# Loops of an attention block begun one place on, folded bias columns, and one mask operation for both axes

**Trace summary.** How to read it: one execution, slowest core, us unless ns; L and a number is a source line. 1 busy time by engine, 2 the same in 40 slices (tenths; PEclk the granted TensorE clock), 3 DMA queues, 4 the chain that set the end, 5 groups by cost and what they waited for, 6 DMA issues and landing times.

```text
span 233.1 us, 7968 instructions
## 1 busy us (share of the span) xinstructions
PE 215.6 (93%) x3210; PEld 188.9 (81%) x3210; DVE 168.0 (72%) x460; ACT 116.1 (50%) x291; POOL 68.3 (29%) x96
## 2 busy tenths in 40 slices
PE   7899899996999999999999999999999999769984
PEld 6557778885789988998899888988898889658862
DVE  5794587559826797579857994699469945886673
ACT  2453525265362838274736563665457454823441
POOL 6400160045112460446044514442424341202100
PEclk9999769999799999999999999999999999999999
DMA  6972101240012401250025002410231023200002
GB/s 231 324 181 60 44 3 22 51 111 3 3 28 51 148 0 21 51 154 0 14 51 157 2 7 52 124 42 1 52 104 68 0 47 72 68 3 0 0 3 90
DMA packets 16398, 14.24 MB, mean 61 GB/s; under 512 B 3712, under 2 KB 15872, under 8 KB 16384
## 3 DMA queue, kind: packets, MB, share of 16 engines
q1 hardware_dynamic: 15120, 12.40, 20.0%
q10 hardware_dynamic: 1264, 1.64, 2.1%
HBM read 7.74 MB, written 2.10 MB: 42 GB/s over the span
## 4 chain that ended last, share of the span: by engine, by line
PE 58%; DVE 17%; issue 13%; POOL 5%; ACT 3%; DVEq 1%; POOLq 0%; ACTq 0%
PE bank L923 18%; PE tiled L923 11%; DVE kv L631 7%; PE tiled L987 7%; PE tiled L1027 6%; POOL rstd L304 3%; PE bank L1180 2%; PE tiled L1180 2%; PE tiled L1010 2%; DVE x L730 2%; ACT xn L372 2%; DVE xn_hi L623 2%; PE bank L930 2%; PE bank L1080 1%; POOL xt_lo L295 1%
## 5 line engine op out<-in xcount | busy, mean ns | idle before, releaser
L404 ACT ACTIVATE o_hi<-o_turned 128x256 fp32r<-128x256 f32 x30 | 12.9, 523 | 31.2 <-DVE o_turned L639 31.2
L304 POOL TENSOR_TENSOR rstd<-var_eps,minus_half 128x4 f32<-128x4 f32 (+1 forms) x10 | 9.3, 930 | 59.7 <-DVE var_eps L607 59.7
L385 ACT ACTIVATE q<-tiled 128x512 f32<-128x512 f32 x16 | 9.6, 598 | 34.4 <-PE tiled L987 32.2
L392 ACT ACTIVATE kv<-tiled,head_scale 128x256 f32<-128x256 f32 x64 | 24.4, 511 | 3.4 <-PE tiled L1010 3.4
L295 POOL TENSOR_TENSOR xt_lo<-xn,xn_hi 128x256 fp32r<-128x256 f32 x14 | 18.4, 1339 | 24.9 <-DVE xn_hi L616 24.9
L1027 PE MATMUL tiled<-kv,q 64*32 64x128 f32 x1024 | 18.0, 283 | 4.9 <-issue 2.7
L639 DVE STREAM_TRANSPOSE o_turned<-tiled 128x512 f32<-128x512 f32 x32 | 20.2, 685 | 2.0 <-PE tiled L1027 2.0
L631 DVE TENSOR_TENSOR kv<-tiled,block_mask 128x512 f32<-128x512 f32 x32 | 19.9, 677 | 2.2 <-PE tiled L1010 2.2
L1027 PEld LDWEIGHTS tiled<-kv,q 64*32 64x32 f32 x1024 | 15.5, 110 | 7.3 <-issue 7.1
L381 ACT ACTIVATE k_v<-bank 128x512 f32<-128x512 f32 x24 | 13.9, 601 | 11.1 <-PE bank L923 8.4
L372 ACT ACTIVATE xn<-bank,nbias,rstd 128x256 f32<-128x256 f32 x30 | 14.6, 564 | 8.4 <-DVE nbias L612 8.4
(11 more groups left out here) (270 smaller groups left out, 663.4 us busy)
## 6 DMA issues: line engine op xcount, KB each, us to landing
v_wide<-k_v SPq DMA_DIRECT2D x122, 32.0 KB, 2.0
x_res<-in_x_dram SPq DMA_DIRECT2D x8, 256.0 KB, 3.3
x_in<-in_x_dram SPq DMA_DIRECT2D x8, 256.0 KB, 2.8
out_dram<-y_out SPq DMA_DIRECT2D x7, 256.0 KB, 2.6
wqkv_in<-in_L_conv_w_qkv_dram SPq DMA_DIRECT2D x2, 384.0 KB, 5.9
wqkv_in<-in_L_conv_w_qkv_dram ACTq DMA_DIRECT2D x2, 384.0 KB, 7.0
wout_in<-in_L_conv_w_out_dram SPq DMA_DIRECT2D x8, 64.0 KB, 4.4
wl<-in_L_conv_Wq_dram SPq DMA_DIRECT2D x1, 256.0 KB, 3.5
```

Of the source, the lines that this page charges most:

```text
L304: pool.tensor_tensor(rstd[:, ks, :], var_eps[:, ks, :], minus_half[:, ks, :], ALU.pow).then_inc(rstd_ready, 1)
L392: last = act.activation(kv[axis][:, 1, :, :, :, head // 2, own].rearrange("p t c s e -> p (t c s) e"), tiled[:, axis, 1, :].rearrange("p ( ...
```

**Old kernel.**

| what | value |
|---|---|
| median time | 234.25 us |
| profiled execution, its own time | 235.34 us |
| its span in the trace | 233.1 us |
| TensorE matmul busy in the span | 215.6 us (93%) |
| VectorE / ScalarE / GpSimd busy | 72% / 50% / 29% |
| one turn of the loop, 106.70 to 130.70 us (queries to queries) | 24.00 us, TensorE busy 23.46 us |
| TensorE's matmul that begins the group variance of image 0 (L941) | at 7.11 us |
| first `queries` (L1027) | at 30.59 us |

**Reference program.**

```python
def reference(x, w_qkv0, w_out0, w_qkv1, w_out1, Wq, bq, Wk, bk, Wv, bv, Wo, bo, sigma):
    # block 1: linear attention (no softmax), 16 heads of 16 channels, along columns and along rows
    def _self_attention(x, w_qkv, w_out, heads):
        q, k, v = jnp.split(x @ w_qkv, 3, axis=-1)              # then split into heads
        dots = jnp.einsum('bhie,bhje->bhij', q, k) * d ** (-0.5)
        out = jnp.einsum('bhij,bhje->bhie', dots, v)            # heads joined again
        return out @ w_out
    x = x + attention_over_h(_gn(x)) + attention_over_w(_gn(x))
    # block 2: softmax attention with a distance penalty, rows and columns
    y = _gn(x)
    q, k, v = y @ Wq.T + bq, y @ Wk.T + bk, y @ Wv.T + bv
    r_attn = softmax(einsum('bhwd,bhkd->bhwk', q, k) - gw * dist(w))
    c_attn = softmax(einsum('bhwd,bgwd->bwhg', q, k) - gw * dist(h))
    out = einsum('bhwk,bhkd->bhwd', r_attn, v) + einsum('bwhg,bgwd->bhwd', c_attn, v)
    return x + out @ Wo.T + bo
```

**Change tried.** The loop bodies of TensorE, VectorE and ScalarE are begun at another place. On TensorE a turn now begins with `queries(b)` and ends with `key_value(b + 1)`, `project_t(b)` and `project_values(b)`, which stood at the start of the next turn. On VectorE `mask_kv(b + 1)` stands at the end of the turn, behind `split_x1(b)`, and `final_sum(b - 1)` moves from before `split_x1` to behind the mask. The order on TensorE inside a steady turn stays as it was; after the loop there is only `queries(LAST)` and what follows it.

The products of both axes lie side by side in one buffer. `mask_kv` waits for both axes and covers them with two VectorE operations of 1024 columns (four of 512 before) and four ScalarE operations of 512 (eight of 256 before).

The bias bk is loaded as column 257 of the key weights, by a DMA that TensorE's wait in front of the first group variance now counts. G and its bias column come from the same matmuls, and the other column and the scalar from two matmuls of 257 columns; the matmuls of one column go. VectorE takes the diagonal out by a product with the identity and a reduction.

```diff
@@ loads, SyncE
-            sp.dma_start(wl1[:, 3, :, :], wo.rearrange("(c p) n -> p c n", p=P)).then_inc(l1_loaded, 16)
-            for i, vector in enumerate((bq, bk, bv)):
+            sp.dma_start(wk_in[:, :, DIM], bk.rearrange("(c p) -> p c", p=P), allow_slow_non_contiguous=True).then_inc(qk_loaded, 16)
+            sp.dma_start(wl1[:, 2, :, :], wo.rearrange("(c p) n -> p c n", p=P)).then_inc(l1_loaded, 16)
+            for i, vector in enumerate((bq, bv)):
@@ ScalarE
-            def mask_kv(b, axis):
-                act.wait_ge(kv_ready, 2 * b + 2 - axis)
+            def mask_kv(b):
+                act.wait_ge(kv_ready, 2 * b + 2)
                 for head in range(FOUR // HEAD):
                     own = slice(head % 2 * HEAD, (head % 2 + 1) * HEAD)
-                    last = act.activation(kv[axis][:, 1, :, :, :, head // 2, own].rearrange("p t c s e -> p (t c s) e"),
-                                          tiled[:, axis, 1, :].rearrange("p (a e) -> p a e", e=PAIR)[:, :, own], ACT.Copy,
-                                          scale=head_scale[:, head:head + 1])
+                    last = act.activation(kv[:, 1, :, :, :, :, head // 2, own].rearrange("p x t c s e -> p (x t c s) e"),
+                                          tiled[:, 1, :, :].rearrange("p x n -> p (x n)").rearrange("p (a e) -> p a e", e=PAIR)[:, :, own],
+                                          ACT.Copy, scale=head_scale[:, head:head + 1])
@@ VectorE
-            def mask_kv(b, axis):
-                dve.wait_ge(kv_ready, 2 * b + 2 - axis)
+            def mask_kv(b):
+                dve.wait_ge(kv_ready, 2 * b + 2)
                 for pair in range(2):
-                    last = dve.tensor_tensor(kv[axis][:, 0, :, :, :, pair, :].rearrange("p t c s e -> p (t c s) e"),
+                    last = dve.tensor_tensor(kv[:, 0, :, :, :, :, pair, :].rearrange("p x t c s e -> p (x t c s) e"),
...
             def batch(b, has_prev):
                 if has_prev:
-                    mask_kv(b, 1)
-                    mask_kv(b, 0)
                     split_x(b + 1)
...
                 coefficients(b + 2, BOTH)
-                if has_prev:
-                    final_sum(b - 1)
                 split_x1(b)
                 if not has_prev:
                     low_values_weights()
+                mask_kv(b + 1)
+                if has_prev:
+                    final_sum(b - 1)
...
                 dve.wait_ge(fold_ready, 2)
-                const(dve.tensor_copy(r_col[:, :], fold_bank[:, DIM:DIM + CC]))
-                dve.tensor_copy(c1[:, :], fold_bank[:, DIM + CC:DIM + 2 * CC]).then_inc(bias_step, 1)
-                dve.tensor_copy(s0[:, :], fold_bank[:, DIM + 2 * CC:DIM + 2 * CC + 1]).then_inc(bias_step, 1)
+                dve.tensor_copy(s0[:, :], column_bank[:, DIM:DIM + 1]).then_inc(bias_step, 1)
+                const(dve.tensor_tensor(scratch[:, :, 0:P], column_bank[:, 0:DIM].rearrange("p (c n) -> p c n", c=CC),
+                                        ident[:, :].unsqueeze(1).broadcast_to([P, CC, P]), ALU.mult))
+                dve.tensor_reduce(c1[:, :], scratch[:, :, 0:P], AX.X, ALU.add).then_inc(bias_step, 1)
@@ VectorE, in front of the loop and behind it
             statistics(1, ONLY_X, moments_of(0, 1))
-            mask_kv(0, 1)
             spread(1, ONLY_X)
-            mask_kv(0, 0)
+            mask_kv(0)
...
-            mask_kv(LAST, 1)
-            mask_kv(LAST, 0)
             low_t(LAST - 1)
@@ TensorE
             def batch(b, has_prev):
-                if has_prev:
-                    key_value(b, 1)
-                    key_value(b, 0)
-                    project_t(b - 1)
-                    project_values(b - 1, 0)
-                    project_values(b - 1, 1)
                 queries(b)
...
+                key_value(b + 1, 1)
+                key_value(b + 1, 0)
+                project_t(b)
+                project_values(b, 0)
+                project_values(b, 1)
@@ TensorE, in front of the loop and behind it
             keep_busy(1)
-            pe.wait_ge(qk_loaded, 2 * 16)
+            pe.wait_ge(qk_loaded, 3 * 16)
             group_variance(0, ONLY_X)
...
             key_value(0, 1)
             group_mean(1, ONLY_X)
-            pe.wait_ge(bias_step, 2)
-            pe.wait_ge(wot_done, 1)
-            fold_columns(0, 0, 1)
+            fold_columns()
+            key_value(0, 0)
             group_variance(1, ONLY_X)
-            key_value(0, 0)
-            fold_columns(1, 1, 0)
-            fold_scalar()
             fold_row()
             batch(0, False)
             with pe.Fori(1, LAST) as b:
                 batch(b, True)
 
-            key_value(LAST, 1)
-            key_value(LAST, 0)
-            project_t(LAST - 1)
-            project_values(LAST - 1, 0)
-            project_values(LAST - 1, 1)
             queries(LAST)
```

More of the change, by code:

```diff
@@ L57, in build @@
         wout_lo = sb("wout_lo", [P, 2, CC, DIM], FP32R)
-        wl1 = sb("wl1", [P, 4, CC, DIM])
+        wl1 = sb("wl1", [P, 3, CC, DIM])
+        wk_in = sb("wk_in", [P, CC, DIM + 1])
         wo_t = sb("wo_t", [P, CC, DIM])
@@ L63, in build @@
         wvo_lo = sb("wvo_lo", [P, CC, WIDE], FP32R)
-        bias_in = sb("bias_in", [P, 3, CC])
+        bias_in = sb("bias_in", [P, 2, CC])
         bq_rep = sb("bq_rep", [P, CC, P])
@@ L109, in build @@
         q = sb("q", [P, 2, CC, TOKENS])
-        kv = [sb(f"kv{axis}", [P, HALVES, TT, CC, NEAR, 2, PAIR]) for axis in range(2)]
+        kv = sb("kv", [P, HALVES, 2, TT, CC, NEAR, 2, PAIR])
         o_turned = sb("o_turned", [P, 2, GROUPS, TURN])
@@ L141, in build @@
         t_bank, vp_banks, s_bank, at_bank, pv_bank = bank[1], [bank[0], bank[6]], bank[7], bank[7], bank[7]
-        fold_bank = bank[7]
+        fold_bank, g_bank, column_bank = bank[7], [bank[7], bank[4]], bank[6]
         last_x_bank, last_t_bank, last_vp_banks = [bank[6], bank[3]], [bank[0], bank[2]], [bank[6], bank[7]]
@@ L429, in batch @@
                 if has_prev:
-                    mask_kv(b, 1)
-                    mask_kv(b, 0)
+                    mask_kv(b)
                     high_t(b - 1)
@@ L450, in batch @@
                 if not has_prev:
-                    high_fold(wvo_hi, 3)
+                    high_values_weights()
             def high_q(axis):
@@ L480, in high_out, with high_g, high_values_weights @@
                                wout_in[:, :, :, :].rearrange("p a c n -> p (a c n)"), ACT.Copy).then_inc(w_hi_done, 1)
-            def high_fold(dst, step, src=fold_bank):
-                act.wait_ge(fold_ready, step)
-                act.activation(dst[:, :, 0:DIM], src[:, :].rearrange("p (c n) -> p c n", c=CC), ACT.Copy).then_inc(fold_hi_done, 1)
+            def high_g():
+                act.wait_ge(fold_ready, 1)
+                for c in range(CC):
+                    last = act.activation(g_hi[:, c, :], g_bank[c][:, 0:DIM], ACT.Copy)
+                last.then_inc(fold_hi_done, 1)
+            def high_values_weights():
+                act.wait_ge(fold_ready, 3)
+                act.activation(wvo_hi[:, :, 0:DIM], fold_bank[:, :].rearrange("p (c n) -> p c n", c=CC), ACT.Copy).then_inc(fold_hi_done, 1)
             normalise_first()
@@ L493, in _ @@
             take_kv(0, 1)
-            high_fold(g_hi, 1)
+            high_g()
             place_first()
@@ L512, in _ @@
                 batch(b, True)
-            mask_kv(LAST, 1)
-            mask_kv(LAST, 0)
+            mask_kv(LAST)
             high_t(LAST - 1)
@@ L756, in low_out, with low_g @@
                                   wout_hi[:, :, :, :].rearrange("p a c n -> p (a c n)").bitcast(FP32), ALU.subtract).then_inc(w_split, 1)
[L758 to L761, removed]
+            def low_g():
+                dve.wait_ge(fold_hi_done, 1)
+                for c in range(CC):
+                    dve.tensor_copy(r_col[:, c:c + 1], g_bank[c][:, DIM:DIM + 1])
+                    last = dve.tensor_tensor(g_lo[:, c, :], g_bank[c][:, 0:DIM], g_hi[:, c, :].bitcast(FP32), ALU.subtract)
+                last.then_inc(fold_split, 1)
             def take_wo():
@@ L778, in low_values_weights @@
                 dve.tensor_copy(wvo_hi[:, :, DIM:WIDE], r_col[:, :].unsqueeze(2).broadcast_to([P, CC, WIDE - DIM])).then_inc(r_split, 1)
-                low_fold(wvo_lo, wvo_hi, 2)
+                dve.wait_ge(fold_hi_done, 2)
+                dve.tensor_tensor(wvo_lo[:, :, 0:DIM], fold_bank[:, :].rearrange("p (c n) -> p c n", c=CC),
+                                  wvo_hi[:, :, 0:DIM].bitcast(FP32), ALU.subtract).then_inc(fold_split, 1)
                 dve.wait_ge(r_split, 1)
@@ L811, in _ @@
             low_qkv(0)
-            low_fold(g_lo, g_hi, 1)
-            dve.wait_ge(bias_loaded, 5 * 16)
+            low_g()
+            dve.wait_ge(bias_loaded, 4 * 16)
             dve.memset(scratch[:, 0, 0:P], 1.0).then_inc(bias_step, 1)
@@ L818, in _ @@
```

(25 more changed lines are left out.)

8 lines of the change are left out of this document (4 added, 4 removed).

**Predicted.** The prediction took TensorE to bound the loop, busy 23.46 of 24.00 us a turn. It summed 234.25 - 1.2 (loop) - 1.8 (behind it) + 1.0 (start) = 232.25 and predicted 232.2 us, range 229.6 to 234.8.

**After the run.** Change in run time: +1.0%.

The change made the kernel slower: 236.31 us (235.28 to 238.10) against 234.78 us (233.06 to 238.45) for the kernel before beside it, a ratio of 1.0104 [1.0071, 1.0138], some 2.4 us. Executions over 1.5% slower than the fastest of their kernel count in the medians and not in the ratios, so a ratio isn't the quotient of two medians. The profiled execution took 236.2 us with a span of 234.0 (235.34 and 233.1 before).

What follows compares the result with a forecast made beforehand.

Steps and rivals of the forecast that it cites:

- start, net of the shorter folding: In front of the loop: the first group variance waits 2.1 us for bk; after the shorter folding's gain, a net loss of 1.0.
- turns of the loop: TensorE's 0.31 us wait for VectorE's mask before the queries goes, about half returns: 0.2 us per turn, 1.2 us won.
- behind the loop: Two TensorE stretches without a visible wait, 1.37 and 0.96 us, before the last queries end: about 1.8 of 2.33 us go.
- The shorter folding: Before the loop: shorter fold columns and the earlier second key-value product bring the first queries forward by some 3 us.
- this limit: The products behind the first queries still wait for the split of image 1, which ended at 31.17 and moves with the start.
- the final sum gives part of the gain back: In the loop: the final sum (0.69 us) delays the splitting and low parts the scores need; about half comes back behind the queries.
- The prediction's bound: In the loop: TensorE is busy 23.46 of 24.00 us, so no reordering wins more than half a microsecond per turn.
- The strongest other side: bk lands as late as Wo, 3.3 us lost unabsorbed; the final sum cancels the loop's gain; gaps behind it move: 237 us.
- the chance of 0.08: Whole kernel slower by over 1%: 0.08, beside 0.50 for within 1% and 0.42 for faster by over 1%.
- the estimate of 6.6 us: At the start: bk, issued at 2.63 us behind two weight loads of 5.9 us, was estimated to land at 9.2 us.

**Why the prediction was wrong.**

The main cause of the slowdown is the wait for bk in front of the first group variance. With that wait and the load's new place alone added to the kernel before, it took 239.84 us, a ratio of 1.0266 [1.0202, 1.0330]. With the whole change but bk awaited only where the columns are folded, and the later arrays no longer moved by an odd 32 bytes, it took 232.20 us, 0.9846 [0.9786, 0.9906]. The prediction was 232.2 us with a range of 229.6 to 234.8; measured were 236.31, a ratio of 1.0104 [1.0071, 1.0138], some 2.4 us more than before. The table compares one trace of each kernel.

| step | predicted, us | in the traces, us |
|---|---|---|
| start, net of the shorter folding | +1.0 | +5.3 |
| entry of the loop | none | -3.0 |
| turns of the loop | -1.2 | -0.2 (four turns) |
| behind the loop | -1.8 | -1.1 |

**The start: the step that failed.** The prediction took the load of the bias bk, issued behind two weight loads, to land at 9.2 us and the group variance to wait 2.1 for it, of which 1.0 would be left. It saw the right wait and sized it wrongly, in three ways.
- bk landed at 11.15 us: 1 KB took 8.5 us, as long as 256 KB beside it, and no earlier than in the kernel before, where it was issued 1 us later and landed at 11.0. The group variance began at 11.20 instead of 7.11, so 4.1 and not 2.1.
- TensorE stood 4.9 us, its granted clock fell, and the products for G behind the wait ran at 0.50 (the 1.2 GHz level): 4.0 us, another 1.6 against the trace of before. The prediction had no such term. With useless matmuls in the wait the clock stayed at 1.00 and the products took 2.1 us, but the kernel still took 236.88 us; in its trace the entry of the loop was 1.6 longer. And in five of seven traces without a wait there the products took 3.4 to 3.8 us as well; what this term is worth on average is open.
- The shorter folding was to absorb 1.1 us. It brought the first `queries` 2.1 us forward against that delay, but the products behind them then waited 1.70 us for the split of image 1, and 0.35 us was left. The prediction named this limit and took it for too mild.

**The loop: the right mechanism, offset by another.** A gain of 0.2 us per turn was predicted. With the new loops and masks and the old folding a turn took 23.82 us against 24.02: that is the 0.20. It came mostly from the joint masks (23.88 with these alone). In the whole change a turn took 23.96, because the 257th column moved the later arrays by 32 bytes: an unused array of 32 bytes in the kernel before made its turn 24.17. The prediction did not consider addresses. That the final sum gives part of the gain back was right: the split behind it, beside the addition on GpSimd that it releases, took 1.11 us instead of 0.69, and with the split in front of the sum a turn took 23.36. GpSimd's addition had met a split before the change as well, the one of x1 (1.10 us); the change only moved it to the split that the scores wait for. The prediction's bound, half a microsecond per turn because TensorE is busy 23.46 of 24.00 us, was too low: 23.36 is 0.66 less than 24.02, and TensorE's busy time fell with it, to 23.14.

**Behind the loop: right in kind.** Two gaps of 1.37 and 0.96 us became one of 1.41; that stretch gained 1.1 of the predicted 1.8. From the last addition to x in the loop to the end of the last `queries` the old order took 15.7 to 16.4 us in five traces; the new order took 13.2 to 13.3 in six and 15.1 to 15.6 in three, and the kernel after is one of the three.

**The entry of the loop: not foreseen, and in part chance.** From the first `queries` of the loop to the addition to x the trace of the kernel before took 15.94 us, with a gap of 1.78 us and a stretch at a granted clock of 0.50, and that of the kernel after 12.89, without either. Three other traces with the old loops and the old folding took 14.2 to 14.3, so about 1.6 of the 3.0 belong to that one trace. Without them the table adds up to +2.6 us, near the 2.4 of the ratio. The other 1.4 came back in three variants of the change (12.6 to 13.2) and not in the one with useless matmuls (14.5); what sets them was not tried.

The strongest other side was named as 237 us, from bk landing as late as Wo with nothing absorbed. Its first part is what happened, with bk at 11.15 later still than Wo's 10.4, while the gaps behind the loop did not merely move; the chance of 0.08 for a kernel slower by over 1% was too low. The profile before had two prices for bk and the estimate of 6.6 us went below both: 7.8 us for Wo at the same place in the queue, and 7.4 us for bk itself, which landed at 11.0 there.

**What to carry to other kernels.**

A load that a wait newly counts should be priced by what stands beside it in its queue, not by its size: 1 KB in 256 pieces landed after 8.5 us here, its own row before said 7.4, and put in front it raised the next load from 3.5 to 7.3 us. A wait at the start costs its length and can cost slower matmuls behind it, so a late operand should be awaited where it is used, with the products that need it split off: the same change so arranged, with its arrays at other addresses too, took 232.20 us instead of 236.31. One trace of each kernel is not enough to add up a difference of 1%: the same stretch at the loop's entry differed by 1.6 us between kernels that had nearly the same code there. And when the half of a change that leaves the loop alone still slows the loop, look at the addresses that it moved.

**What the runs showed of the hardware.**

- TensorE's clock at the start: idle for 2.4 us in front of its first projection it was granted 0.66 and then 0.58, and eight matmuls took 6.27 us instead of 3.6; idle for 4.9 us it was granted 0.72 and then 0.50, and eight products took 4.0 us. With matmuls in that time it stayed at 1.00 and they took 2.1. In four traces without a wait there the products took 3.4 to 3.8 us although the granted clock is given as 1.00, so the times of the matmuls have to be read beside that row.
- Addresses in SBUF: 32 bytes of shift made 30 matmuls of the output projection take 4.27 us instead of 4.15, and a shift of 64 made 4.25. With the arrays 2048 bytes lower it was 4.16. The cause is open.
- VectorE beside GpSimd: the same subtraction of 512 elements from two operands in SBUF took 1.11 us with a GpSimd addition running and 0.69 without.
- A load of 1 KB in 256 pieces took 7.4 to 9.0 us among weight loads and 3.1 us near the front of its queue, where the 256 KB behind it took 7.3 instead of 3.5.
- TensorE's gaps without a wait, at the loop's entry and behind it, were 0.7 to 1.8 us, came at different points and were missing in some traces, also when nothing near them was changed.
